# Language-model layer on one core: attention tiles in five groups of 2, 4, 4, 4, 2 with PSUM banks by stage and group

### What does this kernel compute?

```python
h = concat(emb_n[hash_n(x)] for n in (2, 3, 4)) @ proj_w.T + proj_b    # (16, 128, 128)
a = layernorm(h)
q, k, v = a @ Wq.T + bq, a @ Wk.T + bk, a @ Wv.T + bv                 # 8 heads of 16
q, k = rope(q / 4), rope(k)             # position = index of the batch row
w = softmax(q @ k.T)                    # the 16 rows attend to one another, at each s
h = h + (w @ v) @ Wo.T + bo
x = layernorm(h)
gates = sinkhorn(x @ gate_weight)       # 8 experts, 8 iterations
# each expert takes its 16 best tokens of a row
h = h + scatter(gate * (x[top 16 of each expert] @ experts[e]))
```

### What was edited?

The tiles go in five groups of 2, 4, 4, 4 and 2 tiles (before: four of 4, the last attention in two halves). Each group has its own PSUM bank for each stage, and so has each tile's embedding and each rope product. The embedding slots are 8 in a ring; the first gathers are ordered 0/0, 0/1, 1/0, 0/2, 1/1, 1/2 (tile/table). The output projection takes one float32 product in place of three float16 products of high and low parts, so attnT is copied once, by ACT or DVE. In each engine's list the first group's embedding and layer norm stand between the rope products, and all later stages are ordered anew. Some work changes engines (three embeds on DVE in place of five, two of the five copy_h on DVE in place of none, and others).

```diff
-        PARTS = [Part(k, k) for k in range(SUPER - 1)]
-        PARTS += [Part(SUPER - 1, SUPER - 1, (0, 2)), Part(SUPER - 1, SUPER, (2, 4), HX, QB)]
-        X2T = [bank[n] for n in (VB, VB, VB, KB)]
+        GROUPS = [
+            Group(0, 0, 2, 0, h=1, xt=7, q=0, key=4, v=7, s=1,
+                  p=0, pv=(5,), at=2, wo=6, x2=4),
+            Group(1, 2, 4, 1, h=6, xt=5, q=4, key=1, v=4, s=0,
+                  p=0, pv=(1, 7), at=6, wo=4, x2=7),
+            Group(2, 6, 4, 3, h=6, xt=5, q=1, key=3, v=0, s=3,
+                  p=4, pv=(6, 7), at=7, wo=4, x2=2),
+            Group(3, 10, 4, 5, h=7, xt=2, q=7, key=1, v=3, s=1,
+                  p=1, pv=(0, 1), at=4, wo=3, x2=3),
+            Group(4, 14, 2, 7, h=2, xt=0, q=5, key=6, v=1, s=3,
+                  p=5, pv=(0,), at=1, wo=4, x2=4),
+        ]
+        EMB_BANK = (0, 0, 0, 1, 3, 1, 6, 2, 7, 1, 7, 3, 2, 5, 5, 1)
+        ROPE_BANK = ((5, 2, 3, 4), (7, 6, 5, 2))
...
-            def project_out(p):
-                bias(p.probs_bank[:, p.cols], 2, len(p.tiles))
-                pe.wait_ge(attnT_hi, p.n + 1)
-                for i in p.tiles:
-                    for part in range(2):
-                        pe.matmul(p.probs_bank[:, i * D:(i + 1) * D], attnT[0][:, i, :], w_h[part][:, W_O - W_V:W_O - W_V + D],
-                                  start=False, stop=False)
-                pe.wait_ge(attnT_lo, p.n + 1)
-                for i in p.tiles:
-                    ins = pe.matmul(p.probs_bank[:, i * D:(i + 1) * D], attnT[1][:, i, :], w_h[0][:, W_O - W_V:W_O - W_V + D],
-                                    start=False, stop=(i == p.tiles[-1]))
+            def project_out(g):
+                pe.wait_ge(attnT_copied, g.k + 1)
+                bias(g.wo, 2, g.n)
+                for i in range(g.n):
+                    ins = pe.matmul(g.wo[:, i * D:(i + 1) * D], attnT[:, i, :], w_sb[:, W_O:W_O + D],
+                                    start=False, stop=(i == g.n - 1))
                 ins.then_inc(wo_done, 1)
...
             pe.wait_ge(w_lo, 1)
             pe.wait_ge(rope_in, 16)
-            for j in range(4):
-                rope(0, j)
-            for j in range(4):
-                rope(1, j)
             pe.wait_ge(c_in, 16)
-            pe.wait_ge(setup_done, 1)
...
+            turn_b_rot()
+            rope(0, 0)
+            turn(0)
+            pe.wait_ge(brotT_lo, 1)
+            rope(0, 1)
+            turn(1)
+            project(GROUPS[0], 0)
+            rope(0, 2)
+            project(GROUPS[0], 1)
+            rope(0, 3)
+            rope(1, 0)
+            rope(1, 1)
+            turn(2)
+            rope(1, 2)
+            pe.wait_ge(rope_lo, 2)
+            rope(1, 3)
+            pe.wait_ge(rope_lo, 5)
+            transpose_xn(GROUPS[0])
+            turn(3)
+            query(GROUPS[0])
...
+            query_low(GROUPS[4])
+            key_low(GROUPS[4])
+            weigh_v(GROUPS[3], 0)
+            weigh_v(GROUPS[3], 1)
+            scores(GROUPS[4])
+            pe.wait_ge(attn_ready, 4)
+            value(GROUPS[4])
+            transpose_attn(GROUPS[3])
+            transpose_x2(GROUPS[1])
+            transpose_prob(GROUPS[4])
+            project_out(GROUPS[3])
+            transpose_x2(GROUPS[2])
+            weigh_v(GROUPS[4], 0)
+            transpose_attn(GROUPS[4])
+            project_out(GROUPS[4])
+            transpose_x2(GROUPS[3])
+            transpose_x2(GROUPS[4])
```

More of the change, by code:

```diff
@@ L156, in lm_layer @@
         attn = sb("attn", [P, TPS, D])
-        attnT = halves("attnT", [P, TPS, D])
+        attnT = sb("attnT", [P, TPS, D])
         h2 = sb("h2", [P, TPS, D])
@@ L226, in lm_layer @@
         emb_cleared, pick_cleared = sem("emb_cleared"), sem("pick_cleared")
-        gathered = [[sem(f"gathered{m}_{n}") for n in range(TPS)] for m in range(2)]
+        gathered = [sem(f"gathered{n}") for n in range(8)]
         w_hi, w_lo = sem("w_hi"), sem("w_lo")
@@ L272, in lm_layer @@
         ON_ACT = 1
[L274 to L284, removed]
@@ L286, in lm_layer, with __init__ @@
-        PARTS = [Part(k, k) for k in range(SUPER - 1)]
-        PARTS += [Part(SUPER - 1, SUPER - 1, (0, 2)), Part(SUPER - 1, SUPER, (2, 4), HX, QB)]
-        X2T = [bank[n] for n in (VB, VB, VB, KB)]
+        class Group:
+            def __init__(self, k, first, n, pairs_before, h, xt, q, key, v, s, p, pv, at, wo, x2):
+                self.k, self.first, self.n = k, first, n
+                self.pairs = [range(i, min(i + 2, n)) for i in range(0, n, 2)]
+                self.pairs_before, self.pairs_done = pairs_before, pairs_before + len(self.pairs)
+                self.w = n * SPT
+                self.tokens = n * P
+                self.at = slice(0, n * H)
+                self.rows = slice(first, first + n)
+                self.seqs = slice(first * SPT, (first + n) * SPT)
+                self.h, self.xt, self.q, self.key, self.v, self.s, self.p, self.at_bank, self.wo, self.x2 = (
+                    bank[b][:, 0:self.tokens] for b in (h, xt, q, key, v, s, p, at, wo, x2))
+                self.pv = [bank[b] for b in pv]
@@ L305, in _ @@
             sp.dma_start(exp_sb[:, :, :], experts).then_inc(exp_in, 16)
[L308 to L314, removed]
+            for g in GROUPS:
+                rows = slice(g.first * P, (g.first + g.n) * P)
+                sp.wait_ge(h2_ready, g.k + 1)
+                sp.dma_start(h2_dram[rows, :].rearrange("(i p) d -> p i d", p=P), h2[:, 0:g.n, :]).then_inc(h2_stored, 16)
+                sp.wait_ge(x2_ready, g.pairs_done)
+                sp.dma_start(x2_dram[rows, :].rearrange("(i p) d -> p i d", p=P), x2[:, 0:g.n, :]).then_inc(x2_stored, 16)
+            sp.wait_ge(x2_stored, 16 * N_GROUPS)
             sp.dma_start(x2s[:, :, :], x2_dram.rearrange("(s t) d -> s t d", t=T)).then_inc(x2s_in, 16)
-            sp.wait_ge(h2_stored, 16 * SUPER)
+            sp.wait_ge(h2_stored, 16 * N_GROUPS)
             sp.dma_start(h2s[:, :, :], h2_dram.rearrange("(s t) d -> s t d", t=T)).then_inc(h2s_in, 16)
@@ L327, in _, with gather @@
             tables = (emb_2, emb_3, emb_4)
[L331 to L349, removed]
+            def gather(j, n):
+                pool.indirect_dma_start(
+                    emb[:, j % 8, n, :], None, tables[n],
+                    bass.IndirectOffsetOnAxis(ap=idx_all[:, j, n:n + 1], axis=0),
+                    bounds_check=VOCAB - 1, oob_is_err=False).then_inc(gathered[j % 8], 16)
+            pool.memset(emb[:, 0, :, :], 0.0).then_inc(emb_cleared, 1)
             pool.wait_ge(emb_cleared, 1)
             pool.memset(pick_sb[:, :, :], 0.0).then_inc(pick_cleared, 1)
-            for k in range(SUPER):
-                gather(k)
+            pool.wait_ge(idx_ready, 1)
+            gather(0, 0)
+            pool.wait_ge(idx_ready, 2)
+            gather(0, 1)
+            gather(1, 0)
+            pool.wait_ge(idx_ready, 3)
+            gather(0, 2)
+            gather(1, 1)
+            gather(1, 2)
+            for j in range(2, T):
+                if j >= 8:
+                    pool.wait_ge(embT_done, j - 7)
+                if j == T - 1:
+                    pool.memset(emb[:, j % 8, :, :], 0.0).then_inc(emb_cleared, 1)
+                    pool.wait_ge(emb_cleared, 2)
+                for n in range(NG):
+                    gather(j, n)
             pool.wait_ge(c_in, 16)
@@ new lines, in apply, with apply_h @@
+            def apply(ln, g, pair, src, row, dst):
+                for i in g.pairs[pair]:
+                    ins = act.activation(dst[:, i, :], src[:, row + i, :], ACT.Identity, bias=ln.shift_by[:, g.k, i:i + 1],
+                                         scale=ln.rstd[:, g.k, i:i + 1])
+                return ins
+            def apply_h(g, pair):
+                act.wait_ge(ln_h.shift_ready, g.k + 1)
+                wait_freed(act, xnT_done, g.k)
+                apply(ln_h, g, pair, h, g.first, xn).then_inc(xn_ready, 1)
@@ new lines, in take_q, with mask_q @@
+            def take_q(g):
+                act.wait_ge(q_done, g.k + 1)
+                wait_freed(act, qx_ready, g.k * Q_PAIRS)
+                act.activation(QT[:, 0, 0:g.w, :], g.q.rearrange("p (t s) -> p s t", t=T), ACT.Copy).then_inc(q_hi, 1)
+            def mask_q(g, pair):
+                act.wait_ge(q_lo, g.k + 1)
+                wait_freed(act, scores_done, g.k)
+                for head in (2 * pair, 2 * pair + 1):
+                    ins = act.activation(Qx[:, :, 0:g.w, head, :], QT[:, :, 0:g.w, :], ACT.Copy,
+                                         scale=group[:, head:head + 1])
+                ins.then_inc(qx_ready, 1)
@@ L558, in _ @@
-            guess_rstd(ln_h2, 3)
-            copy_x2T(2)
-            apply_h2(3, 0)
-            copy_x2T(3)
+            embed(0)
+            take_rope(0, 0)
+            take_b_rot()
+            copy_bias_rows()
+            embed(1)
+            take_rope(0, 1)
+            copy_h(GROUPS[0])
+            take_rope(0, 2)
```

(383 more changed lines are left out.)

797 lines of the change are left out of this document (244 added, 553 removed).

### What did one profiled run look like?

One profiled execution on the slowest core, in us unless ns is written; L12 is line 12 of the kernel. 1 busy time (PEld: TensorE's weight loads), 2 busy tenths in 40 slices (PEclk: granted clock), 3 DMA queues, 4 the chain that ended last, 5 costly groups with the idle time before them and its releaser, 6 DMA issues.

```text
span 160.2 us, 4386 instructions
## 1 busy us (share of the span) xinstructions
PE 107.8 (67%) x1786; PEld 91.5 (57%) x1786; DVE 108.8 (68%) x349; ACT 75.9 (47%) x144; POOL 52.5 (33%) x58
## 2 busy tenths in 40 slices
PE   0059378099758999899898769569076665169930
PEld 0015167079648999689786658367055553159920
DVE  2785800626487989899878989998725355874690
ACT  3157021332855955799655991743414100027840
POOL 3777777777777778620000000000000000000030
PEclk9999999759985899999959857955855555558995
DMA  3851111121112122220202002102249100000027
GB/s 102 280 159 49 51 49 51 49 53 49 53 49 53 49 53 53 71 62 4 68 4 65 4 4 85 50 0 66 71 115 427 47 0 0 0 0 4 4 68 196
DMA packets 9284, 10.49 MB, mean 65 GB/s; under 512 B 1392, under 2 KB 7792, under 8 KB 9008
## 3 DMA queue, kind: packets, MB, share of 16 engines
q1 hardware_dynamic: 7728, 7.11, 14.1%
q0 software_dynamic: 1536, 3.10, 7.3%
HBM read 7.11 MB, written 3.15 MB: 64 GB/s over the span
## 4 chain that ended last, share of the span: by engine, by line
PE 47%; DVE 28%; ACT 12%; issue 8%; DMA 1%; DVEq 0%; SPq 0%
PE bank L648 6%; PE bank L608 5%; PE bank L609 5%; PE bank L610 4%; DVE Px L1138 4%; PE bank L875 3%; PE bank L884 3%; PE bank L668 2%; PE bank L910 2%; PE bank L656 2%; ACT embT L370 2%; PE bank L636 2%; PE bank L614 2%; PE bank L744 2%; ACT Qx L416 2%
## 5 line engine op out<-in xcount | busy, mean ns | idle before, releaser
L344 POOL DMA_INDIRECT emb<-emb,idx_all x48 | 48.7, 1014 | 17.2 <-issue 13.4
L361 POOL TENSOR_TENSOR res<-res,h2s 128x512 f32<-128x512 f32 x1 | 1.3, 1256 | 85.4 <-ACT res L599 85.4
L648 PE MATMUL bank<-w_sb,embT 128*128 128x128 f32 x96 | 15.8, 310 | 5.2 <-DVE embT L1088 2.8
L648 PEld LDWEIGHTS bank<-w_sb,embT 128*128 128x128 f32 x96 | 13.9, 217 | 7.2 <-DVE embT L1088 3.6
L608 PE MATMUL bank<-V_hi,Px 128*128 128x17 f16 x128 | 10.7, 173 | 3.5 <-DVE Px L1138 3.5
L608 PEld LDWEIGHTS bank<-V_hi,Px 128*128 128x128 f16 x128 | 10.1, 99 | 4.0 <-DVE Px L1138 4.0
L1046 DVE BATCH_NORM_STATS2 ln_h_stats<-h 128x6 f32<-128x128 f32 x16 | 3.5, 279 | 11.4 <-ACT h L374 11.4
L575 ACT ACTIVATE xg<-bank 128x512 f16<-128x512 f32 x4 | 2.4, 597 | 18.5 <-PE bank L910 18.5
L1138 DVE TENSOR_SCALAR Px<-PT,of_slot 128x1024 f16<-128x1024 f16 (+1 forms) x30 | 10.9, 435 | 0.1
L370 ACT ACTIVATE embT<-bank 128x384 f32<-128x384 f32 x11 | 5.1, 485 | 11.6 <-PE bank L636 11.6
L610 PE MATMUL bank<-V_hi,Px 128*128 128x17 f16 x128 | 10.6, 172 | 0.0
(11 more groups left out here) (202 smaller groups left out, 358.9 us busy)
## 6 DMA issues: line engine op xcount, KB each, us to landing
h_scratch<-h SPq DMA_DIRECT2D x4, 256.0 KB, 2.3
x_scratch<-x SPq DMA_DIRECT2D x4, 256.0 KB, 2.3
x2s<-x_scratch SPq DMA_DIRECT2D x1, 1024.0 KB, 4.7
h2s<-h_scratch SPq DMA_DIRECT2D x1, 1024.0 KB, 6.8
out<-res SPq DMA_DIRECT2D x4, 256.0 KB, 2.8
emb<-emb,idx_all POOLq DMA_INDIRECT x48, 2.6
exp_sb<-experts SPq DMA_DIRECT2D x1, 512.0 KB, 6.2
w_sb<-weights SPq DMA_DIRECT2D x1, 454.0 KB, 3.1
```

Source lines behind the costliest of these rows:

```text
L344: pool.indirect_dma_start(emb[:, k % 2, i, n, :], None, tables[n], bass.IndirectOffsetOnAxis(ap=idx_all[:, tile, n:n + 1], axis=0), bounds ...
L648: ins = pe.matmul(bank[HX][:, i * D:(i + 1) * D], embT[:, i, n * D:(n + 1) * D], w_sb[:, W_PROJ + n * D:W_PROJ + (n + 1) * D], start=False ...
```

### What were the times without the change?

| | us |
|---|---|
| time, median of 3 (162.68 to 163.42) | 163.09 |
| time of the profiled execution | 162.03 |
| its span, first to last instruction | 160.2 |
| PE busy (matmuls / weight loads) | 107.8 / 91.5 |
| DVE busy | 108.8 |
| ACT busy | 75.9 |
| POOL busy | 52.5 |
| mean granted TensorE clock, share of full | 0.795 |

### Faster or slower?

The edit saved 2.7% of the run time.

The changed kernel takes 158.47 us (158.16 to 159.14) against 163.14 us of the kernel before on the same chip: a ratio of 0.9732 (95% interval 0.9687 to 0.9777). That is 4.7 us, under half of the 10.6 that were forecast, and above the range's upper end of 158.

What follows compares the result with a forecast made beforehand. Bound up to the logits by engines waiting for first tiles, then nearly full DVE and PE. Gains of 8, 2 to 3 and 1 us, less 1 to 2, were summed as 10 to 11 off 163.1: 152.5 us, range 147 to 158.

Steps and rivals of the forecast that it cites:

- The forecast of the path: Up to the logits near 118 us, engines wait for first tiles, then DVE and PE nearly full; 41 us behind untouched.
- the worth of the head: Start of the kernel: first query near 21 us, 13 us earlier, moving two tiles' work forward, counted as 8 us.
- The tail: End of the kernel: last group has two tiles and a single chain, not two interleaving halves; gain 2 to 3 us.
- The output projection's 1 us: Each group: single attnT copy and float32 output projection take one 0.7 us pass off DVE; gain 1 us.
- The strongest way to the other side: Each group: in-order engine waits, extra steps on full DVE give back the early start; about 165 us; slower: chance 0.05.
- the fifth group's own cost: Five groups instead of four: 96 more query and key products, one more set of small layer-norm steps; costs 1 to 2 us.

### Why was the prediction right in direction and wrong in size?

**The main cause of the gain is the early start of the first group; it came half as early as forecast, and in front of it the gathers leave little room.** The changed kernel is 4.7 us faster (158.47 against 163.14). With the first group held back by 3.65 us, and nothing else altered, it took 160.94 us, 2.5 us more (3.3 by the ratios to the old kernel, 0.9937 and 0.9732, each uncertain by about 0.5 per cent, 0.8 us): some 70 to 90 per cent of that part of the start is on the path. In the change the copy of the first transposed tiles comes 6.4 us earlier than in the old kernel (27.06 against 33.49). An estimate at that rate gives 4.4 to 5.9 us for the start, which covers the whole 4.7 us and leaves nothing on balance for the rest of the change; the rate was measured for 3.65 us of the 6.4 alone.

**The forecast of the path was right.** It said that the engines wait for the first tiles and that the 41 us behind the logits are not touched; the logits moved from 118.7 to 115.3 us and the part behind them did not.

**The step that failed is the worth of the head.** The prediction said that the first query would come near 21 us, 13 us earlier, and that this moves "some 8 us of a full engine" forward, worth 8 us. Both halves were too large: the head came 6.4 us earlier, and all of it together with the rest of the change was worth 4.7.

- The query came at 27.7 us. The eight products that fold the rotation into the query and key weights (rope products), and their copies, still had to be done; they were only interleaved. From the list of waits of the kernel after (us in total, times, longest), DVE stood 6.6 us in two places, waiting for ACT's high halves of them:

```profile
DVE wq_rot_lo L1248 <- ACT wq_rot_hi L490: 6.6, 2, 3.8
```

- By 36 us DVE had done 17.2 us of work, before the change 16.6. DVE has as much to do up to the logits in both kernels (85.5 and 85.1 us), so its work moved forward was 0.6 us, not 8, and 2.9 us by 68 us; the logits came 3.4 us earlier.
- A still earlier head bought nothing that could be measured. With the rope products and their copies left out, the first transposed tiles came 2.3 us earlier, PE had 5.4 us less to do by 36 us (16.8 against 22.2), and the kernel took 157.92 us, 0.5 us less by the medians, none less by the ratios. Its chain of waits up to 62 us is the gathers, one every 1.3 us, and PE waits for them at 33.76 us (0.53 us) and 44.99 us (1.04 us). A gather that took 2.33 us in that one execution made the chain behind 45 us up to 1.3 us longer. The prediction had the gathers' end near 70 us in its text, but never asked how far a faster head could run before it met them. The changed kernel itself all but meets them: its transposes of tile 13 begin at 61.5 us, 2.8 us after that tile's last gather was issued, and a landing takes 2.6 us by the median.

The other terms of the sum were smaller. As they are written, 8, 2 to 3 and 1 us less 1 to 2 us, they come to 9 to 11 us and not 10 to 11; the forecast time takes 10.6.

**The tail was mis-sized.** Forecast were 2 to 3 us from a last group of two tiles. From the last reduction to the scores' maximum to the logits, the kernel before takes 17.2 us and the kernel after 16.5:

```profile
101.53 0.44 DVE smax L1118
```

```profile
98.76 0.42 DVE L1192 TENSOR_REDUCE smax<-bank 128x16 f32<-128x256 f32 x1
```

The first line is the chain of waits of the kernel before (logits at 118.72), the second the timeline of the kernel after (logits at 115.30). That this 0.7 us is due to the two tiles was not tried by a run of its own.

**The output projection's 1 us was not there.** The float32 product with one copy, put alone into the kernel before, gave 162.48 against 162.85 us, and a ratio of 1.0013 (0.997 to 1.0056), which leaves no room for 1 us (0.6 per cent). Why is open: the pass that it takes off DVE stands twice in the old kernel's chain of waits, so it was not simply off the path.

```profile
60.99 0.69 DVE attnT_lo L1092
...
77.97 0.70 DVE attnT_lo L1092
```

**The clock was not in the sum.** In the changed kernel PE's granted clock is at half (1.2 GHz) from about 67 to 74 us and from 85 to 101 us, where PE is nearly always busy. With the score and value-weighing products widened to up to 64 and 68 columns the clock stayed at full (2.4 GHz) until 104 us and the kernel took 155.72 us, 2.7 us less by the medians and 1.0 less by the ratios. But the kernel before gains 1.2 us by the same edit (0.7 by the ratio), so this toll explains at most some 1.5 us of the shortfall, and the intervals do not separate that from zero. The delay of the first group still costs 3.5 us at full clock by the medians (159.26 against 155.72) and 2.4 by the ratios, so the clock does not explain what the start is worth, though these two intervals (0.9723 to 0.9907 and 0.9583 to 0.9757) overlap a little.

The strongest way to the other side that was named, in-order waits in each group that give the early start back, did not happen: DVE's idle time between 36 and 100 us went down from 9.9 to 8.2 us (64 us less its busy time).

What stays open: the runs do not tell the fifth group's own cost (forecast as 1 to 2 us) and the worth of the freer PSUM banks apart from each other, and no run has an earlier head at full clock.

### What carries over to other kernels?

Work that starts earlier is worth only as much as the next pace-setter lets through: before an early start is counted, lay the landing times of the inputs (here a gather every 1.3 us, landing 2.6 us after its issue) beside the consumer's times, and find the point where the faster consumer meets them. Count what was moved as busy time of an engine that is full later on and whose total work does not change, up to a fixed moment, rather than as time by which the first result came earlier. A wait that delays the start by a known amount is one line, and measures whether a start is on the path.

### What did the runs show of the hardware?

TensorE's clock fell while the engine was working. In the changed kernel it ran mostly 16- and 17-column products back to back; the two stretches ahead of the fall and the two behind it, PE alone (busy, clock, DMA share, GB/s):

```profile
80.00:82.00 2.00, 2.00 (x64) 1.00 0.42 131
82.00:84.00 2.00, 1.68 (x68) 1.00 0.04 8
84.00:86.00 2.00, 1.76 (x58) 0.62 0.03 8
86.00:88.00 2.00, 2.00 (x21) 0.50 0.00 0
```

The engine was idle for 0.56 us of these 8, and yet the clock went to half; with the same products made wider it did not (1.00 from 80 to 88 us, idle for 0.24 us). The Trainium skill, "TensorE: Matmul & The Clock Gate", section "What's actually happening", says that "the default state is throttled, and activity releases the throttle", and names the throttled state idle. The trace agrees that the clock follows what the engine does, but an engine that its rows call busy for nearly all the time can be slowed as well; here the measurement decides.

Half the clock cost narrow products nothing here and wider ones up to double. 32 query products of 16 columns took 0.84 us at full clock (27.90 us) and 0.84 us at half (89.85 us), whereas four float32 transposes took 0.67 us at full and 1.11 at half, and value products of 128 columns start 0.055 us apart at full (32.67, 32.72, 32.78 us) and 0.11 at half (98.95, 99.06, 99.17). From the chain of waits of the kernel after:

```profile
27.90 0.84 PE bank L709 x32
...
39.65 0.67 PE bank L695 x4
...
69.37 1.11 PE bank L695 x4
...
89.85 0.84 PE bank L709 x32
```

Widening was cheap: at full clock, products of 16 columns start 25 ns apart in the changed kernel (82.83, 82.85, 82.88 us), those of 64 columns about 29 ns in the widened one (14 of them start from 81.72 to 82.09 us). The same page of the Trainium skill, section "Wait — 56ns, not 53.3ns?", gives a floor of about 25 ns from start to start however small the product is; the trace agrees, with 25 ns.
